# Second layer and heavy attention: exponentials and row sums before the transpose, values as 32-column weights, output left unturned

### What does this kernel compute?

```python
x = x + L0_attn(ln(x)) + L0_ffn(ln(x))
xn = layernorm(x)
x = x + L1_attn(xn) + L1_ffn(xn)          # L1_attn: Chebyshev features, no softmax

def light_local_attn(x, gamma, wq, wkv, wo):
    xn = rmsnorm(x, gamma)
    q = xn @ wq
    k, v = jnp.split(xn @ wkv, 2, axis=-1)
    q, k, v = (win(q) * SCALE, win(k), win(v))      # windows of 128, 8 heads of 64
    attn = jax.nn.softmax(jnp.einsum('bwhid,bwhjd->bwhij', q, k), axis=-1)
    out = jnp.einsum('bwhij,bwhjd->bwhid', attn, v)
    return out.transpose(0, 1, 3, 2, 4).reshape(b, n, HID) @ wo

def heavy_attn(xq, context, scores_kv, gamma, wq, wkv_t, wo):
    ...
    v = v * scores_kv[:, None, None, :, None]
    attn = jax.nn.softmax(jnp.einsum('bhid,bhjd->bhij', q, k), axis=-1)
    out = jnp.einsum('bhij,bhjd->bhid', attn, v)
    return out.transpose(0, 2, 1, 3).reshape(b, nq, HID) @ wo

def L1_ffn(x, ...):
    light_out = light_local_attn(x, ...)
    scores_q, idx_q = route(x, q_routing_token, 128)     # 50 steps of coordinate descent, then top_k
    scores_kv, idx_kv = route(x, kv_routing_token, 256)
    routed_out = heavy_attn(x[idx_q], x[idx_kv], scores_kv, ...) * scores_q[..., None]
    return light_out + zeros_like(x).at[idx_q].set(routed_out)
```

### What was edited?

- The exponentials are taken ahead of the turn, straight from the scores: ScalarE runs one instruction per head (eight per window, four per heavy half), with the negated row maximum as bias, and accumulates the row sums in the same instruction. VectorE negates the maxima, takes reciprocals of the sums and multiplies the exponentials by them (`shares`). TensorE turns those, and ScalarE copies them out as they are.
- To weigh, the values are the weights, in pieces of 32 columns, four to a group, and the turned shares the moving data, 128 columns. The output comes with features on partitions, so the turn of the output and its step are gone; ScalarE copies it and the projection takes it.
- The column of ones beside the values is gone. The output of the weighing and the projection lie in banks of their own, so other waits apply.
- The lists of steps are in another order, and the steps of the routing end at another place in them.

```diff
 def over(steps, slots, end):
 
-    spread, each = [], len(slots) / end
+    spread = []
     for k, step in enumerate(steps):
-        for slot in slots[int(k * each):int((k + 1) * each)] if k < end else ():
+        for slot in slots[k * len(slots) // end:(k + 1) * len(slots) // end] if k < end else ():
             spread.extend(slot)
         spread.append(step)
-    return spread if end < len(steps) else spread + [step for slot in slots[int(end * each):] for step in slot]
+    return spread
 
 
 TURN_ORDER = [(name, int(n)) for name, n in (step.split(".") for step in """
-    scores.0 cheb_v.0 cheb_k.0 cheb_q.0 turn_xr.0 keys.0 turned_scores.0 queries.0 keys.1 local_k.0 local_q.0 keys.2
-    keys.3 local_q.1 weigh.0 scores.1 turn_out.0 local_q.2 queries.1 local_q.3 keys.4 turned_scores.1 queries.2
-    project_out.0 local_k.1 queries.3 sum_keys.0 weigh.1 scores.2 sum_keys.1 turn_out.1 sum_keys.2 sum_keys.3 queries.4
-    project_out.1 turned_scores.2 kv.0 local_v.0 kv.1 local_v.1 weigh.2 scores.3 local_v.2 local_k.2 turn_out.2 kv.2
-    local_k.3 turned_scores.3 project_out.2 cheb_out.0 cheb_out.1 cheb_out.2 weigh.3 keep.0 norm.0 cheb_project.0
-    cheb_project.1 cheb_project.2 local_v.3 turn_out.3 cheb_project.3 project_out.3
+    scores.0 cheb_v.0 shares.0 cheb_k.0 cheb_q.0 turn_xr.0 turned_scores.0 keys.0 keys.1 local_k.0 weigh.0 keys.2
+    local_q.0 keys.3 queries.0 scores.1 keys.4 local_q.1 local_q.2 queries.1 queries.2 local_q.3 project_out.0 shares.1
+    sum_keys.0 local_k.1 sum_keys.1 turned_scores.1 queries.3 queries.4 local_v.0 sum_keys.2 scores.2 sum_keys.3 weigh.1
+    kv.0 kv.1 shares.2 local_k.2 local_v.1 local_k.3 kv.2 project_out.1 turned_scores.2 local_v.2 weigh.2 scores.3
+    cheb_out.0 cheb_out.1 keep.0 norm.0 project_out.2 shares.3 cheb_out.2 cheb_project.0 turned_scores.3 cheb_project.1
+    weigh.3 local_v.3 project_out.3 cheb_project.2 cheb_project.3
 """.split())]
-OF_WINDOWS = ("scores", "turned_scores", "weigh", "turn_out", "project_out")
+OF_WINDOWS = ("scores", "shares", "turned_scores", "weigh", "project_out")
 FRONT = [step for step in TURN_ORDER if step[0] not in OF_WINDOWS + ("norm", "keep", "keys", "queries")]
-CUTS_END = ("cheb_out", 0)
+CUTS_END = ("local_k", 2)
 
 
...
 LAST_ORDER = """
-    scores.0 scores.1 turned_scores.0 pick weigh.0 pick turned_scores.1 scores.2 turn_out.0 project_out.0 pick weigh.1
-    scores.3 turn_out.1 turned_scores.2 project_out.1 weigh.2 turn_out.2 turned_scores.3 pick place.0 project_out.2
-    weigh.3 turn_out.3 place.1 project_out.3
+    scores.0 scores.1 shares.0 turned_scores.0 pick weigh.0 pick shares.1 turned_scores.1 scores.2 project_out.0 pick
+    weigh.1 scores.3 shares.2 turned_scores.2 project_out.1 weigh.2 shares.3 turned_scores.3 pick place.0 project_out.2
+    weigh.3 place.1 project_out.3
 """.split()
 
...
-        lv = [m.sb(f"lv{a}", [P, T, HL, HDL + 1]) for a in range(2)]
+        lv = [m.sb(f"lv{a}", [P, T, HL, HDL]) for a in range(2)]
         mx = m.sb("mx", [P, 8])
-        below = m.sb("below", [P, 2, 4, P])
+        minus_mx = m.sb("minus_mx", [P, 2, 4])
+        shares = m.sb("shares", [P, 2, 4, P])
         PT = m.sb("PT", [P, 2, S])
         rsum = m.sb("rsum", [P, 2, 4])
-        o = m.sb("o", [P, 4, 2, HDL])
         oT = m.sb("oT", [P, 4, P])
...
                     elif name == "turned_scores":
-                        pe.wait_ge(below_made, upto(b, T, n + 1))
+                        pe.wait_ge(shares_made, upto(b, T, n + 1))
                         for par in range(2):
                             for c in range(4):
-                                ins = pe.transpose(ps[:, score_banks(i, n) + par, c * P:(c + 1) * P], below[:, par, c, :], g.ident[:])
+                                ins = pe.transpose(ps[:, score_banks(i, n) + par, c * P:(c + 1) * P], shares[:, par, c, :], g.ident[:])
                         ins.then_inc(st_made, 1)
                     elif name == "weigh":
                         if n == 0:
                             pe.wait_ge(lv_made, upto(b, 4, 4))
                         pe.wait_ge(exped, upto(b, T, n + 1))
-                        pe.wait_ge(x_made, upto(b, T, n))
-                        for h in range(HL):
-                            c, par = divmod(h, 2)
-                            ins = pe.matmul(ps[:, 2 + par, c * (HDL + 1):(c + 1) * (HDL + 1)], lhsT=PT[:, par, c * P:(c + 1) * P],
-                                            rhs=lv[a][:, n, h, :], start=True, stop=True)
+                        pe.wait_ge(oT_made, upto(b, T, n))
+                        for c in range(4):
+                            for quarter in range(4):
+                                par, half = divmod(quarter, 2)
+                                of_head = slice(32 * half, 32 * half + 32)
+                                ins = pe.matmul(ps[32 * quarter:32 * quarter + 32, 2, c * P:(c + 1) * P],
+                                                lhsT=lv[a][:, n, 2 * c + par, of_head], rhs=PT[:, par, c * P:(c + 1) * P],
+                                                start=True, stop=True)
                         ins.then_inc(pv_done, 1)
-                    elif name == "turn_out":
-                        pe.wait_ge(o_made, upto(b, T, n + 1))
-                        for c in range(4):
-                            ins = pe.transpose(ps[:, turn_bank(i), c * P:(c + 1) * P], o[:, c, :, :], g.ident[:])
-                        ins.then_inc(o_turned, 1)
                     elif name == "project_out":
                         pe.wait_ge(oT_made, upto(b, T, n + 1))
+                        pe.wait_ge(x_made, upto(b, T, n))
                         out = ps[:, 3, Y_COLS]
                         for c in range(4):
                             ins = pe.matmul(out, lhsT=oT[:, c, :], rhs=g.wol[:, c, :], start=c == 0, stop=c == 3)
...
+                    elif name == "scores":
+                        act.wait_ge(max_made, upto(b, T, n + 1))
+                        act.wait_ge(st_made, upto(b, T, n))
+                        for par in range(2):
+                            for c in range(4):
+                                ins = act.activation(shares[:, par, c, :], ps[:, score_banks(i, n) + par, c * P:(c + 1) * P], ACT.Exp,
+                                                     bias=minus_mx[:, par, c:c + 1], accum_out=rsum[:, par, c:c + 1])
+                        ins.then_inc(powers_made, 1)
                     elif name == "turned_scores":
                         act.wait_ge(st_made, upto(b, T, n + 1))
                         act.wait_ge(pv_done, upto(b, T, n))
-                        act.activation(PT[:], ps[:, score_banks(i, n):score_banks(i, n) + 2, :], ACT.Exp).then_inc(exped, 1)
-                    elif name == "turn_out":
-                        act.wait_ge(o_turned, upto(b, T, n + 1))
+                        act.copy(PT[:], ps[:, score_banks(i, n):score_banks(i, n) + 2, :]).then_inc(exped, 1)
+                    elif name == "weigh":
+                        act.wait_ge(pv_done, upto(b, T, n + 1))
                         act.wait_ge(y_made, upto(b, T, n))
-                        act.copy(oT[:], ps[:, turn_bank(i), :]).then_inc(oT_made, 1)
+                        act.copy(oT[:], ps[:, 2, :]).then_inc(oT_made, 1)
...
-                        dve.tensor_copy(lv[nxt][:, n, :, 0:HDL],
+                        dve.tensor_copy(lv[nxt][:, n],
...
                     elif name == "scores":
 
                         dve.wait_ge(scored, upto(b, T, n + 1))
-                        dve.wait_ge(below_made, upto(b, T, n))
+                        dve.wait_ge(powers_made, upto(b, T, n))
                         scores = ps[:, score_banks(i, n):score_banks(i, n) + 2, :].rearrange("p b (c k) -> p (b c) k", c=4)
                         link(dve.tensor_reduce(mx[:], scores, AX.X, ALU.max))
-                        dve.wait_ge(st_made, upto(b, T, n))
-                        dve.tensor_tensor(below[:].rearrange("p b c k -> p (b c) k"), scores,
-                                          mx[:].rearrange("p (h a) -> p h a", a=1).to_broadcast([P, HL, P]),
-                                          ALU.subtract).then_inc(below_made, 1)
-                    elif name == "weigh":
-
-                        dve.wait_ge(pv_done, upto(b, T, n + 1))
-                        dve.wait_ge(o_turned, upto(b, T, n))
-                        O = ps[:, 2:4, 0:4 * (HDL + 1)].rearrange("p b (c d) -> p b c d", c=4)
-                        link(dve.reciprocal(rsum[:], O[:, :, :, HDL]))
-                        for par in range(2):
-                            ins = dve.tensor_tensor(o[:, :, par, :], O[:, par, :, 0:HDL],
-                                                    rsum[:, par, :].rearrange("p (c a) -> p c a", a=1).to_broadcast([P, 4, HDL]),
-                                                    ALU.mult)
-                        ins.then_inc(o_made, 1)
```

(116 more changed lines are left out.)

### Where does the old version spend its time?

The page is one execution under the profiler, slowest core; times in us unless marked ns, Lnnn a source line. Parts: engine busy times, 40 slices in busy tenths (PEclk is TensorE's granted clock), DMA queues, the critical chain, the costliest instruction groups (busy, mean ns, idle before and its releaser), DMA issues. The chain is left out here.

```text
span 1006.8 us, 20739 instructions
## 1 busy us (share of the span) xinstructions
PE 922.8 (92%) x7817; PEld 642.4 (64%) x7850; DVE 753.8 (75%) x2099; ACT 462.9 (46%) x830; POOL 43.9 (4%) x60
## 2 busy tenths in 40 slices
PE   3789999999999999789999999998999876999996
PEld 1455656565665655336677777665766675888885
DVE  5798888988888788686766766778989774565753
ACT  2257676766667666365253525252525211232231
POOL 8100101010000000000000000000000000000000
PEclk9899999999999999899999999999999987999998
DMA  5561414233232500000000000000000000000000
GB/s 161 108 140 29 83 34 67 55 53 59 51 63 38 79 6 3 2 3 2 2 1 2 2 2 1 2 4 1 1 2 1 2 1 1 11 12 11 22 12 21
DMA packets 24155, 28.85 MB, mean 29 GB/s; under 512 B 5143, under 2 KB 21239, under 8 KB 22615
## 3 DMA queue, kind: packets, MB, share of 16 engines
q1 hardware_dynamic: 24055, 27.52, 13.7%
HBM read 18.10 MB, written 8.45 MB: 26 GB/s over the span
## 5 line engine op out<-in xcount | busy, mean ns | idle before, releaser
L706 DVE TENSOR_REDUCE l_mx<-ps 128x1 f32<-128x512 f32 (+3 forms) x352 | 212.8, 637 | 32.9 <-PE ps L490 28.7
L602 ACT ACTIVATE l_PT<-ps 128x512 f32<-128x512 f32 x320 | 178.6, 591 | 95.4 <-PE ps L514 93.2
L486 PE MATMUL ps<-l_kS,l_qS 128*128 128x512 bf16 (+1 forms) x511 | 129.0, 305 | 4.2 <-ACT wvh L583 2.3
L510 PE MATMUL ps<-l_qS,l_kS 128*128 128x128 bf16 (+3 forms) x480 | 110.0, 296 | 0.3
L528 PE MATMUL ps<-l_PT,l_va 128*32 128x512 f32 (+3 forms) x1024 | 89.2, 443 | 0.0
L490 PE MATMUL ps<-maskb,identb 128*128 128x128 bf16 (+2 forms) x352 | 87.0, 247 | 0.2 <-issue 0.2
L514 PE MATMUL ps<-maskb,identb 128*128 128x256 bf16 (+1 forms) x320 | 80.7, 252 | 5.0 <-issue 4.9
L486 PEld LDWEIGHTS ps<-l_kS,l_qS 128*128 128x128 bf16 x512 | 48.3, 100 | 54.8 <-issue 26.2
L1185 PEld LDWEIGHTS ps<-l_lv,l_PT 128*128 128x128 f32 x512 | 62.2, 196 | 23.6 <-issue 20.0
L1185 PE MATMUL ps<-l_lv,l_PT 128*128 128x65 f32 x512 | 64.1, 280 | 6.3 <-DVE xs L1444 5.1
L510 PEld LDWEIGHTS ps<-l_qS,l_kS 128*128 128x128 bf16 x512 | 44.6, 98 | 37.5 <-issue 15.6
(11 more groups left out here) (292 smaller groups left out, 1822.1 us busy)
## 6 DMA issues: line engine op xcount, KB each, us to landing
by_feature<-l_part SPq DMA_DIRECT2D x16, 384.0 KB, 2.5
l_kS<-by_feature SPq DMA_DIRECT2D x30, 128.0 KB
l_qS<-by_feature SPq DMA_DIRECT2D x15, 192.0 KB
l_kS<-by_feature SPq DMA_DIRECT2D x34, 64.0 KB
out_dram<-xs SPq DMA_DIRECT2D x8, 256.0 KB, 2.3
l_qS<-by_feature SPq DMA_DIRECT2D x15, 128.0 KB
l_qS<-by_feature SPq DMA_DIRECT2D x17, 64.0 KB
xs<-in_L_attn_x_dram SPq DMA_DIRECT2D x2, 256.0 KB, 3.0
```

What stands on the lines that cost most here:

```text
L486: pe.matmul(ps[:, bank, x * N:(x + 1) * N], lhsT=q[:, h, qt * P:(qt + 1) * P], rhs=k[:, h, 0:N], start=x == 0, stop=False)
L510: pe.matmul(ps[:, bank, c:c + N], lhsT=kS[a][:, h, kt * P:(kt + 1) * P], rhs=qS[a][:, h, kt * P:S], start=c == 0, stop=False)
L602: act.activation(PT[:, n % PT_SLOTS, :], ps[:, BANK_S + (b * N_EXP + n) % SLOTS, :], ACT.Exp).then_inc(exped, 1)
L706: dve.tensor_reduce(mx[:, grp % 2, qt, heads[0]:heads[-1] + 1], ps[:, BANKS_MAX[(b * N_MAX + n) % 3], 0:len(heads) * (qt + 1) * P].rearran ...
```

### How fast was the old version?

| | |
|---|---|
| time, median of 3 | 1015.31 us (1010.94 to 1016.4) |
| the profiled execution: time, span | 1008.52 us, 1006.8 us |
| TensorE: matmuls, weight loads | 922.8 us (92%), 642.4 us (64%) |
| VectorE | 753.8 us (75%) |
| ScalarE | 462.9 us (46%) |
| mean granted clock of TensorE | 0.976 |

### What happened to the run time?

Change in run time: +0.75%.

The changed kernel takes 1020.86 us (median of 13 runs, 1016.78 to 1025.71) against 1013.99 us of the kernel before in the same runs (13, 1009.34 to 1020.92): a ratio of 1.0075, 95% interval 1.0049 to 1.0100. It is slower, by less than 1%. The profiled execution has a span of 1015.1 us, against 1006.8.

What follows compares the result with a forecast made beforehand. TensorE was taken to set the pace except in the last turn. Seven full turns save about 20 us, the last loses about 3, eight heavy batches save about 14: 31 us off, 984 us, range 955 to 1010.

Steps and rivals of the forecast that it cites:

- What bounds the kernel: TensorE sets the pace, busy 39.29 of 40 us in the attention turns and 39.43 in the heavy part.
- What a full turn saves: Seven full turns: 1.5 us of TensorE freed a window, 6 a turn; after waiting 2 to 4 a turn, about 20.
- The length of the path: In each window, the path from scores to the turn grows from about 3 to 6.5 us.
- Where TensorE waits: On each window's path to the turn: 4 to 6 us of projections laid in, TensorE waiting about 1 us more.
- The last turn: Last turn of the layer, a chain of waits with no next batch to project: loses about 3 us.
- The heavy part: Eight heavy batches: 2.3 us of TensorE freed each, 1.5 to 2 saved each, about 14 us.
- The way to a slower time that I named: Exponentials 0.5 us each, path 9 us a window, 3 us more waiting in 32 windows: 1035 us; slower 0.13.

### Why was the prediction wrong?

I forecast 984 us, faster by 3%; the change made the kernel 0.75% slower, 1020.86 us against 1013.99 (ratio 1.0075, 1.0049 to 1.0100).

**The main cause.** The change buys time on TensorE and pays for it with a longer way from the scores to the turned shares, and the price is as high as the gain. Both were measured apart. The kernel before with the new weighing alone (no turn of the output, the division left out) took 950.0 us against 1011.8: the gain is 62 us, or 6.2%, and at most that, since a whole kernel must divide. The softmax front of the change, with the lists that it needs, then puts 67 us back on: the span goes from 948.1 to 1015.1 us, 36.2 in the seven full turns, 17.1 in the last turn, 13.9 in the heavy part. With the multiply left out of the new front, so that neither kernel divides, the span is 1000.4 us: 52 us of the 67 are the longer front and its lists, and 15 the multiply (48 and 23 by the medians). One exponential in place of the eight with sums takes 27 us off the changed kernel (987.8 us of span; 31 by the medians). The front's share shows under the lists of the change too: with the old front in them, which does not divide, the span is 974.4 us instead of 1015.1.

**What bounds the kernel: right.** I said that TensorE sets the pace of the turns and of the heavy part. Where its work alone was cut, and with it the division, the turns fell from 49.0 to 44.9 us and a heavy batch, from one start to the next, from 18.1 to 16.1. In the seven turns that is 29.2 us less for 33.2 us less of TensorE's busy time.

**What a full turn saves: the step that failed.** I said that the new weighing frees 1.5 us of TensorE a window and 6 us a turn, and that waiting leaves 2 to 4 of these, about 20 us in seven turns. They took 7.0 us more. The groups of the weighing and of the turn of the output did fall by 1.50 us a window, and TensorE's idle time did rise by about the 1 us a window that I gave it: 27.6 us over 28 windows, from 16.3 to 43.8. But its busy time fell by 20.6 us and not by 42. One part of that is the gain: with the new weighing alone TensorE's busy time fell by 33.2 us and the turns by 29.2, 4.2 us a turn instead of 6. The other part is the price. Against that kernel, the new front with its lists made TensorE wait 23.6 us more (20.3 to 43.8), and the same 3270 matmuls took 12.6 us longer (293.7 to 306.3): 36.2 us, 1.3 us a window. I had allowed some 22 us, all of it waiting, and had put slower passes at nothing.

**The length of the path: right.** I reckoned that the way from the end of the scores to the turn grows from about 3 to 6.5 us, with eight exponentials of 0.35 us. They start 0.34 us apart, and over the 28 windows of the full turns the way went from 3.4 to 6.9 us on the mean.

**Where TensorE waits: not where I looked.** I said that 4 to 6 us of projections laid into the path leave TensorE about 1 us of waiting a window. At the turn of the shares TensorE hardly waits, 3.4 us in 24 windows. But the work laid into the path hangs on it too: ScalarE and VectorE take their steps in one order, so the copies and products of the projections stand behind the exponentials and the multiply. The largest waits are at copies of ScalarE (11.8, 6.0 and 5.3 us in six turns). Moving two of these copies ahead of the exponentials took 17.8 us of waiting away at their places and brought no gain (1024.5 us): the wait for the shares rose from 3.4 to 15.7 us and that ahead of one group of projections from 4.2 to 10.3. Here the wait is that of the path, and the order only chose where it shows.

**The last turn: near by luck.** I gave it a loss of 3 us, and it lost 1.8, but as the difference of two terms that I had not reckoned. With the new weighing and the old front it fell by 15.3 us, from 53.5 to 38.2: its chain lost the turn of the output, and the division, which that kernel leaves out. The new front put 17.1 us back on. The clock has a part in both: the mean granted in the last turn was 0.81 before, 0.91 with the new weighing alone and 0.75 after, and the same 316 matmuls took 28.0 us in the second and 34.1 in the third.

**The heavy part: the price mis-sized.** I gave it a gain of 14 us; 2.7 came. The freed time was nearly right, 2.1 us a batch where I had reckoned 2.3 (16.6 us over eight). The price is 1.7 us a batch, where I had allowed 0.3 to 0.8: at the turn of the shares alone TensorE waits 13.7 us over eight batches, where the turn in the kernel before waited 3.0, and against the kernel with the new weighing alone the same 1254 matmuls took 5.1 us longer.

**The way to a slower time that I named: right in kind, not in cause.** I named exponentials of 0.5 us and 3 us more of waiting in each of 32 windows, 1035 us. The exponentials took 0.34 us, as in my own sum, and the kernel was slower all the same. The 1035 us do not follow either: 96 us of waiting, less 66 us freed in eight turns and eight batches, would be 1045 us.

**The lists.** They are not the cause by themselves: with the old lists the changed kernel takes 1116 us, with 78.4 us of waiting for the shares in six turns. But list and front hold each other: 44.9 us a turn with the old front and the old lists, 48.3 with the old front and the new lists, 50.0 with both new, 63.8 with the new front and the old lists.

**What stays open.** The kernels with the old front leave out the division by the row sums; what a division that suits the new weighing would cost was not measured, so 950 us is the size of the gain and not the time of a whole kernel. The runs without the multiply and with one exponential shorten the path and free an engine's queue at the same time; that the path counts more rests on the moved copies. And why the same matmuls take 12.6 us longer in the seven turns was not taken apart. Passes at the lower clock are at most some 7 us of it, and they fall on groups behind waits (one group of 192 unchanged passes went from 18.1 to 20.4 us).

### What carries over to other kernels?

Work taken off the busiest engine is worth what the next limit leaves of it: before counting it, follow one iteration through all engines, and price every step that the change moves into the loop, not only on the engine that it relieves. Here 1.5 us less on TensorE per window came with 3.5 us more on the path between two of its own steps. Laying other work into such a gap helps, 50.0 us a turn instead of 63.8 here, but work that passes through the same queues waits there as well; and a wait that an order removes is a gain only if the sum of the waits falls, so add them up over the whole turn.

### What did the runs show of the hardware?

An exponential with a row sum is two records on ScalarE, an ACTIVATE of 376 ns for 128 columns and an accumulator read of 216 ns. They overlap, and heads follow each other every 0.34 us, 2.9 us for 1024 columns, where one exponential over 1024 columns without a sum took 1.02.

In the seven turns TensorE's mean granted clock was 1.00 before and 0.98 after the change. One place where it fell, behind a wait that the kernel before did not have, in three neighbouring stretches of the changed kernel:

```profile
core 0: us, PE busy (x) PEld busy (x) DVE busy (x) ACT busy (x) POOL busy (x), PEclk, DMA share, GB/s
730.00:733.00 3.00, 0.98 (x11) 0.16 (x9) 2.90 (x8) 3.00 (x13) 0.00 (x0) 0.97 0.01 3
733.00:736.50 3.50, 3.50 (x16) 0.90 (x13) 3.43 (x6) 1.94 (x4) 0.00 (x0) 0.54 0.02 5
736.50:740.00 3.50, 3.50 (x34) 2.06 (x33) 1.68 (x3) 1.63 (x2) 0.00 (x0) 1.00 0.00 0
```

In the first TensorE is busy 0.98 of 3 us, since it waits 2.02 us for a copy of the local queries on ScalarE; in the second, granted 0.54 on the mean and so nearly all at the lower of the two levels (1.2 GHz), it is busy throughout, and two passes of 512 columns take 2.08 us, where the same two take 1.12 us in another turn at full clock. A mean of 0.98 over the seven turns says that some 4% of their 350 us, 14 us, ran at the lower level, and as that is half of the full clock I estimate from it at most some 7 us: a second price, smaller than the 23.6 us of added waiting.
